# Four banks in place of two for the selection of rows by products, with the loops written out

## What was changed

The products and the transposed selections get four PSUM banks each (banks 0 to 3 and 4 to 7), and the selection has four places. VectorE makes three selections before it keeps the first transposed one, and stays three ahead. TensorE waits for evictions of four tiles before, where it waited for those of two tiles before. The loops of ScalarE and VectorE over the tiles are written out.

```diff
-        selb = view(work, 2268, 2, GB, HF)
+        selb = view(work, 5400, 4, GB, HF)
...
-            with act.Fori(0, TILES // 2) as i:
-                for s in range(2):
-                    t = 2 * i + s
-                    act.wait_ge(S("hg_ps"), t + 5)
-                    for k in range(KC):
-                        nc.scalar.activation(hgT[:, k, :, ds(t * GB, GB)].rearrange("p h b -> p b h"),
-                                             psum[:, s, k * P:(k + 1) * P].rearrange("p (b h) -> p b h", b=GB), ACT.Copy).then_inc(S("hgT_ready"), 1)
+            for t in range(TILES):
+                act.wait_ge(S("hg_ps"), t + 5)
+                for k in range(KC):
+                    nc.scalar.activation(hgT[:, k, :, t * GB:(t + 1) * GB].rearrange("p h b -> p b h"),
+                                         psum[:, t % 4, k * P:(k + 1) * P].rearrange("p (b h) -> p b h", b=GB), ACT.Copy).then_inc(S("hgT_ready"), 1)
...
-            def select_tile(t, s):
-                dve.wait_ge(S("hg_ps"), t + 3)
-                nc.vector.tensor_tensor(selb[:, s, :, :], sel[:, t, :].unsqueeze(1).to_broadcast([P, GB, HF]),
+            def select_tile(t):
+                if t >= 4:
+                    dve.wait_ge(S("hg_ps"), t + 1)
+                nc.vector.tensor_tensor(selb[:, t % 4, :, :], sel[:, t, :].unsqueeze(1).to_broadcast([P, GB, HF]),
                                         headmask.unsqueeze(2).to_broadcast([P, GB, HF]), ALU.mult).then_inc(S("selb_ready"), 1)
 
-            def keep_selection(t, s):
+            def keep_selection(t):
                 dve.wait_ge(S("hg_ps"), t + 5)
-                nc.vector.tensor_copy(sel_all[:, t, :], psum[:, 2 + s, 0:P]).then_inc(S("sel_all_ready"), 1)
-
-            select_tile(0, 0)
-            with dve.Fori(0, TILES // 2 - 1) as i:
-                for s in range(2):
-                    select_tile(2 * i + s + 1, 1 - s)
-                    keep_selection(2 * i + s, s)
-            select_tile(TILES - 1, 1)
-            keep_selection(TILES - 2, 0)
-            keep_selection(TILES - 1, 1)
+                nc.vector.tensor_copy(sel_all[:, t, :], psum[:, 4 + t % 4, 0:P]).then_inc(S("sel_all_ready"), 1)
+
+            for t in range(3):
+                select_tile(t)
+            for t in range(TILES):
+                if t + 3 < TILES:
+                    select_tile(t + 3)
+                keep_selection(t)
...
             for t in range(TILES):
-                s = t % 2
                 pe.wait_ge(S("selb_ready"), t + 1)
-                pe.wait_ge(S("sel_all_ready"), t + 1)
-                pe.wait_ge(S("hgT_ready"), 2 * t + 2)
-                selm = selb[:, s, :, :].rearrange("p b h -> p (b h)")
+                if t >= 4:
+                    pe.wait_ge(S("sel_all_ready"), t - 1)
+                    pe.wait_ge(S("hgT_ready"), 2 * t - 2)
+                selm = selb[:, t % 4, :, :].rearrange("p b h -> p (b h)")
                 for k in range(KC):
-                    nc.tensor.matmul(psum[:, s, k * P:(k + 1) * P], x3[:, t, k * P:(k + 1) * P], selm, start=True, stop=True)
-                nc.tensor.transpose(psum[:, 2 + s, 0:P], selm, ident).then_inc(S("hg_ps"), 1)
+                    nc.tensor.matmul(psum[:, t % 4, k * P:(k + 1) * P], x3[:, t, k * P:(k + 1) * P], selm, start=True, stop=True)
+                nc.tensor.transpose(psum[:, 4 + t % 4, 0:P], selm, ident).then_inc(S("hg_ps"), 1)
```

## What the kernel has to compute

```python
h = jnp.transpose(x, (1, 0, 2))
probs = jax.nn.softmax(h @ Wg, axis=-1)
_, idx = jax.lax.top_k(jnp.transpose(probs, (0, 2, 1)), cap)
hg = jnp.take_along_axis(h[:, None, :, :], idx[..., None], axis=2)
hg = jnp.transpose(hg, (1, 0, 2, 3))
q = jnp.einsum('hbcd,hde->hbce', hg, Wq) + bq[:, None, None, :]
...
outs = jnp.zeros_like(t).at[b_ids, tok].add(ao)
```

## The kernel as it stood

| | before |
|---|---|
| median of three runs | 1121.97 us (1121.87 to 1122.98) |
| the profiled execution | 1121.52 us |
| its span in the trace | 1119.7 us |
| TensorE busy / VectorE busy / ScalarE busy | 87% / 59% / 38% of the span |

### Its profile

The page is one execution under the profiler, slowest core; times in us unless marked ns, Lnnn a source line. Parts: engine busy times, 40 slices in busy tenths (PEclk is TensorE's granted clock), DMA queues, the critical chain, the costliest instruction groups (busy, mean ns, idle before and its releaser), DMA issues.

```text
span 1119.7 us, 22392 instructions
## 1 busy us (share of the span) xinstructions
PE 978.6 (87%) x7332; PEld 800.7 (72%) x7332; DVE 657.7 (59%) x1573; ACT 430.4 (38%) x900; POOL 335.4 (30%) x270
## 2 busy tenths in 40 slices
PE   7579979999289999999999999669799999795764
PEld 6368867887278888888888888545477777574533
DVE  0476636778754444444444444379589999454546
ACT  1145556674022222222222222135467777463214
POOL 0000000223451715157150600173155555130105
PEclk9699989999689999999999999979989999896977
DMA  7401135332355234142330000154201111300343
GB/s 282 153 38 47 56 119 175 106 107 72 108 169 198 78 113 156 44 156 76 119 142 29 30 30 25 32 158 145 82 18 43 44 46 43 105 1 34 98 160 111
DMA packets 68780, 104.85 MB, mean 94 GB/s; under 512 B 15093, under 2 KB 53717, under 8 KB 66365
## 3 DMA queue, kind: packets, MB, share of 16 engines
q1 hardware_dynamic: 51613, 54.97, 16.1%
q0 software_dynamic: 5904, 34.61, 8.7%
q10 hardware_dynamic: 11184, 14.20, 3.5%
HBM read 74.60 MB, written 30.41 MB: 94 GB/s over the span
## 4 chain that ended last, share of the span: by engine, by line
PE 77%; DVE 9%; DMA 5%; ACT 3%; issue 3%; POOL 1%; SPq 0%; DVEq 0%; POOLq 0%; ACTq 0%
PE psum L1783 21%; PE psum L1798 11%; PE psum L1633 6%; PE psum L1873 5%; PE psum L1791 3%; PE psum L1898 3%; PE psum L1911 3%; PE psum L1685 3%; PE psum L1699 2%; PE psum L1656 2%; PE psum L1953 2%; PE psum L1920 1%; DMA h_scratch<-wexp 1%; PE psum L2010 1%; PE psum L1927 1%
## 5 line engine op out<-in xcount | busy, mean ns | idle before, releaser
L1266 DVE TENSOR_TENSOR work<-work,psum 128x512 f32<-128x512 f32 x86 | 59.2, 688 | 213.5 <-ACT work L765 213.5
L1783 PE MATMUL psum<-w_high,xT_high 128*128 x344 | 138.7, 403 | 1.1 <-DVE xT_low L1260 1.1
L1783 PE MATMUL psum<-w_low,xT_high 128*128 x344 | 135.3, 393 | 0.0
L1783 PE MATMUL psum<-w_high,xT_low 128*128 x344 | 135.1, 393 | 0.0
L765 ACT ACTIVATE work<-psum 128x512 f32<-128x512 f32 x86 | 51.6, 600 | 206.5 <-PE psum L1783 206.5
L1798 PE MATMUL psum<-w_high,hidT_high 128*128 x344 | 103.4, 301 | 0.6 <-DVE hidT_low L1273 0.6
L1798 PE MATMUL psum<-w_low,hidT_high 128*128 x344 | 96.1, 279 | 0.0
L1798 PE MATMUL psum<-w_high,hidT_low 128*128 x344 | 95.9, 279 | 0.0
L558 POOL TENSOR_TENSOR w_low<-big,w_high 128x6144 fp32r<-128x6144 f32 x7 | 94.2, 13458 | 0.6
L556 POOL CAST w_high<-big 128x6144 fp32r<-128x6144 f32 x7 | 37.3, 5322 | 187.9 <-PE psum L1798 177.9
L1783 PEld LDWEIGHTS psum<-w_low,xT_high 128*128 128x128 f32 x344 | 65.0, 189 | 14.1
(11 more groups left out here) (291 smaller groups left out, 2268.4 us busy)
## 6 DMA issues: line engine op xcount, KB each, us to landing
big<-in_w_gu POOLq DMA_DIRECT2D x7, 2048.0 KB, 8.2
work<-v_scratch SPq DMA_DIRECT2D x32, 256.0 KB
big<-in_w_down POOLq DMA_DIRECT2D x7, 1024.0 KB, 10.7
work<-slot_in_scratch SPq DMA_DIRECT2D x43, 128.0 KB, 2.1
slot_out_scratch<-work ACTq DMA_DIRECT2D x43, 128.0 KB, 1.7
v_scratch<-work SPq DMA_DIRECT2D x18, 256.0 KB, 2.0
work<-in_rope SPq DMA_DIRECT2D x18, 192.0 KB, 2.4
work<-in_patches SPq DMA_DIRECT2D x4, 768.0 KB, 7.6
```

The lines of the kernel that those rows point to most:

```text
L1266: nc.vector.tensor_tensor(hid[:, s, :], sil[:, s, :], psum[:, 2 * s + 1, :], ALU.mult).then_inc(S("hid_ready"), 1)
L1783: m = nc.tensor.matmul(psum[:, 2 * half + a, :], f32r(x_[:, s, k, :]), f32r(w_[:, ds(at + k * 2 * F + a * F + half * 512, 512)]), start=(k ...
```

## Forecast, written ahead of the run

A round trip bound the two-bank gathering stage; 13 or 14 tiles would take about 8 us instead of about 12.5, ending the stage some 4.7 us earlier, at 1037.9. Kernel forecast: 1117.3 us, between 1115.5 and 1119.6.

## On the chip

Run time stayed within half a per cent, down by 0.43%.

The changed kernel took 1118.73 us (median of 11 runs, 1114.82 to 1120.26) where the kernel before took 1122.77 us (11 runs, 1118.77 to 1130.13). The ratio is 0.9957 with a 95% interval of 0.994 to 0.9974: 0.43% faster, some 4.8 us, where the two medians differ by 4.0 us.

The account below looks back on a forecast made before the run.

Parts of the forecast that it names:

- the stage was bound by a round trip and not by an engine: Stage gathering each head's chosen rows, 18.6 us: with two banks a tile takes 0.93 us, though TensorE needs about 0.56.
- Which return it was: Between tiles of the gathering stage: transposition done, VectorE's next selection of 0.30 us, the loop's branch, first product slow to begin.
- the gain from writing out the loops lies within the sum: VectorE's and ScalarE's tile loops in the gathering stage: branches taken away, counted within the some 4.7 us gain.
- the tile time falls to ScalarE's 0.58 us: Gathering stage at full clock: the return leaves the chain, tile time falls to the largest engine share, ScalarE's 0.58 us.
- the stretch at the low clock lasts as long as before: Gathering stage until about 1029 us, clock 0.50, TensorE nearly always busy: gains little, passes 4 to 5 tiles as before.
- the stage's gain reaches the end: Nothing runs beside the gathering stage and the heads wait for all evictions, so its gain should reach the kernel's end.
- The strongest way to be slower: Clock stays 0.50 through the gathering stage into heads, or longer programs stall when fetched; kernel near 1126 us; slower, chance 0.04.

## Looking back

### Why the prediction was right

It forecast 1117.3 us, between 1115.5 and 1119.6; the median is 1118.73 us. Against 4.7 us forecast, the ratio of 0.9957 is 4.8 us of 1122.8, with an interval of 2.9 to 6.7 us, and the medians differ by 4.0. That it meets the forecast to a tenth is luck; the mechanism, below, is not.

**The main cause is the depth: four banks and selections three tiles ahead, taken together, take the return to TensorE out of the chain of waits, and a tile's time falls from 0.93 to 0.56 us.** It is shown by a kernel that has the depth but keeps the loops: its stage takes 13.61 us where the kernel before takes 18.58 us, both with the clock rising late (5.7 and 5.5 us after the first product), and the whole kernel takes 0.995 (0.9934 to 0.9967) of the time before.

*That the stage was bound by a round trip and not by an engine* was right. Before, two tiles took 1.85 us, with ScalarE idle 0.70 us of it, and TensorE needed 0.56 us a tile where nothing made it wait. The Trainium skill says in "Perfetto Trace Analysis", section "Optimization Strategy", that the same gap repeated along an engine that should be full can mean that there is too little memory for the next tile; the same page says under "Matmuls" to rotate independent groups through different PSUM banks, so that evictions overlap. By that, more banks should help here, and the trace agrees: with one selection ahead and loops written out, four banks for two took the tile from 0.79 to 0.70 us.

*Which return it was* is richer than the prediction, which named VectorE's next selection and the loop's branch. Both are in it, and the loop weighs more than the selection. The chain of the kernel before, just as the clock rose (L2059 is the transposition, L1500 the copy of a transposed selection, L1503 VectorE's loop, L1495 the next selection):

```profile
1028.90 0.23 PE psum L2059
...
1029.28 0.06 DVE work L1500
...
1029.37 0.06 DVEq L1503
...
1029.81 0.30 DVE work L1495
...
1030.16 0.71 PE psum L2058 x4
```

From the end of the transposition (1029.13) to the next product (1030.16) this return takes 1.03 us; with the tile's own 0.71 and 0.12 us that is the turn of two tiles. Where the loops are written out, still with two banks, VectorE begins the copy 0.02 us after the transposition in place of 0.15, and the selection 0.21 us after the copy in place of 0.53:

```profile
1031.20 0.29 DVE L1498 COPY work<-psum 128x128 f32<-128x128 f32 x1 [0.50 <-PE psum L2054]
...
1031.41 0.28 DVE L1493 TENSOR_TENSOR work<-work,const 128x128 f32<-128x128 f32 x1
```

So the loop, its branch and its register operations together, was some 0.45 us of the return, and without it this return would leave about 1.40 us for two tiles (an estimate: 1.85 less 0.45). There are two returns, one behind the other. With the loops written out and still two banks, the chain goes through ScalarE instead: 0.62 us of eviction, 0.14 of signal, 0.68 and 0.12 of TensorE, 1.58 us for two tiles. With selections three ahead and two banks it is the same 1.58 us. With four banks and one selection ahead, loops written out, two tiles take 1.40 us, and TensorE waits for the selection again, in a return without the loop. Only both together give 0.56 us. Neither part's gain can be added to the other's.

*That the gain from writing out the loops lies within the sum* was right. Alone, at two banks, it takes the tile from 0.93 to 0.79 us and the kernel to 0.9978 of its time (0.9961 to 0.9995), about half of the kernel's whole gain; ScalarE's return keeps it from more. With four banks and three selections ahead it takes nothing from the tile: 0.56 us with loops and without, thirteen tiles in 7.28 and 7.24 us.

*That the tile time falls to ScalarE's 0.58 us* was near, but TensorE's own 0.56 us sets the pace in the chain, and ScalarE follows at 0.57.

*That the stretch at the low clock lasts as long as before*, and the stage ends 13.8 us after the first product, was off by 1.1 us: it took 12.73 us, and 12.52 in another execution. The mis-sized term is the low-clock stretch: 3.8 and 3.4 us in these two executions, not some 4.9. With the rise at 5.7 us the same depth gave 13.61 us, close to the forecast. So of the 5.85 us that the stage lost between the first two traces, about 5.0 are the depth (18.58 less 13.61) and about 0.9 the clock. As far as the traces show, the clock's part is not the change's doing (see the last section).

*That the stage's gain reaches the end* holds over all runs (the kernel gained 4.0 us by the medians and 4.8 by the ratio), but not trace by trace. The two first traces differ by 1.6 us only: the changed kernel's stage began 3.58 us later, since in the first attention layer, where both programs are the same, TensorE was granted 0.90 for 1.00 over 50 us, and what follows the stage was 0.67 us longer.

*The strongest way to be slower*, a clock that stays at 0.50 when TensorE is fed without pauses, did not come about: it rose within 5.7 us in all eight traces, and no trace shows a fetch of the longer programs in the stage's chain.

### What to carry to other kernels

Where two buffers are used in turn among three engines, list every return to the engine that should be full, with its length, and deepen all of them at once: here either half alone left 0.70 to 0.79 us a tile, and both gave 0.56. The loops cost 0.45 us a turn of two tiles while they lay on such a return; behind four buffers and selections three ahead, loops of four tiles cost nothing in the chain, and need not have been written out. When single executions differ by as much as the change is worth, measure the stage in the trace, and compare stages in which the clock rose at the same time.

### What the runs showed of the hardware

The granted clock stood at 0.50 at each start of this stage, after 13 us in which TensorE was busy 2.9 us, and went to 1.00 once TensorE worked steadily. These are the two levels, 1.2 and 2.4 GHz: four passes that follow other work take 0.85 us at one and 0.45 at the other. The Trainium skill says in "TensorE: Matmul & The Clock Gate", part 1, "What's actually happening", that the slow level is the default and activity releases it, and under "What you observe" that the point of the change differs from run to run, there by half a microsecond. The traces agree that the clock rises after steady work and that the point differs, but here it lay up to 2.3 us apart between different kernels, while two executions of one kernel were 0.1 and 0.4 us apart (5.5 and 5.6, 3.8 and 3.4).

The point fell into two groups in eight traces, 3.4 to 3.8 us and 5.5 to 5.7 us after the first product, worth about 0.9 us of this stage. The groups part before the stage begins. The clock had fallen 13.3 to 13.7 us before the first product in the four early traces, and 14.8 to 15.0 us before it in the four late ones. Here is the window from 14 to 13 us before the first product in the first trace of the kernel before (late), and then of the changed kernel (early):

```profile
1010.13:1011.13 1.00, 1.00 (x7) 1.00 (x6) 0.00 (x0) 0.40 (x2) 0.00 (x0) 0.50 0.00 0
```

```profile
1013.71:1014.71 1.00, 0.95 (x9) 0.84 (x8) 0.00 (x0) 0.61 (x2) 0.16 (x1) 0.87 0.00 0
```

The programs are the same there. How well TensorE was fed in the stage did not choose the group either: two banks had 3.6 us once, four banks 5.7 once, and the changed kernel and the one with its loops put back both had TensorE without a pause for the first three tiles (3.57 and 3.56 us). Four of five traces with written-out loops were early and none of three with loops; that the written-out loops bring the early rise is not excluded by this count, but that the groups part before the changed code runs speaks against it.

In the heads after the stage the clock fell for about 3 us to 0.50 in four traces, both of the changed kernel and one of the two of the kernel before among them, and not in the other four. What followed the stage took 76.7 to 77.7 us with the fall and 74.5 to 76.3 us without, 1.8 us apart on average, against the 4.0 to 4.8 us of this change. That the fall alone makes this difference is not shown.
